# Heads and transitions of a four-layer residual kernel in another order

## What was changed

It changes the order of work in six places. Layer 0 uses four pairs of PSUM banks (0, 2, 4, 6), the LoRA A products four banks of their own, the rest of gate and up the banks 5 and 7, and x0 and xn are laid out in the order PLACE. The W0 matrices are gathered in the order in which the pairs need them, and the identity is added in two stages. For group 0 the matrices A are gathered straight into `raw`, and GpSimd's gathers for group 1 wait for the first down result. T4 is made in the head, in place in x0 after its store, where before it was made from split parts inside the first unit. The activation pieces are loaded in another order between the other loads, and the last block (k = 20) of the first chunk of a group is taken from `upt`, not from DRAM. The S4D tables are made in half steps from ahead of the first down step on, their product comes one block earlier, and the x of group 1 is loaded in two halves.

```diff
+PLACE = (2, 3, 4, 7, 0, 1, 5, 6)
-        DOWN, TDB, RESTB = 5, 3, 4
-        L0_BANKS = (0, 2, 4)
+        DOWN, TDB = 5, 3
+        L0_BANKS = (0, 2, 4, 6, 4, 6, 0, 2)
+        T_BANKS = (0, 2, 4, 6)
+        REST_BANKS = (5, 7)
...
             def gather_a_0(j):
...
+                if j >= 2:
+                    sp.wait_ge(lo_done[i], nth(head(0, j)))
...
-                    sp.dma_start(agu_of[c, :, b * wa:(b + 1) * wa], agu[k]).then_inc(agu_in[j], 16)
+                    sp.dma_start(flat(i, b * wa, (b + 1) * wa), agu[k]).then_inc(agu_in[j], 16)
...
             def begin_down(c):
                 g = c // 2
                 last = unit(g, FULL - 1)
+                sd, sb = of_down(c, DOWN0A_U), of_down(c, DOWN0B_U)
+                sp.wait_ge(down_gathered, (g + 1) * 2 * CB * 32)
                 if c % 2 == 0:
+                    sp.wait_ge(act_stored, 2 * 16 * (last - 1))
+                    sp.wait_ge(pe_step, PE_STEPS * last + P1)
+                    load_act(c, 0)
+                    sp.wait_ge(lo_step, 4 * last + 3 + CREDIT_LO)
+                    load_a_down(c, AD0_U)
+                    sp.wait_ge(pe_step, PE_STEPS * last + P6)
+                    for n in range(1, 4):
+                        load_act(c, n)
                     sp.wait_ge(lo_step, 4 * last + 4 + CREDIT_LO)
-                sp.wait_ge(down_gathered, (g + 1) * 2 * CB * 32)
-                load_a_down(c, AD0_U)
-                s = of_down(c, DOWN0A_U)
-                load_unit(s, down_a_parts(s % 2, 0))
-                if c % 2 == 0:
-
+                    load_unit(sd, down_a_parts(sd % 2, 0))
+                    store_act(g, FULL - 2)
+                    sp.wait_ge(pe_step, PE_STEPS * last + P2)
+                    for n in range(4, 6):
+                        load_act(c, n)
                     sp.wait_ge(act_stored, 2 * 16 * last)
-                    for n, step in enumerate((P1, P6, P6, P6, P2, P2)):
-                        sp.wait_ge(pe_step, PE_STEPS * last + step)
-                        load_act(c, n)
+                    load_act(c, NSPLIT - 1)
+                else:
+                    load_a_down(c, AD0_U)
+                    load_unit(sd, down_a_parts(sd % 2, 0))
                 load_a_down(c, AD1_U)
+                load_a_down(c, AD2_U)
+                load_unit(sb, down_b_parts(c, sb % 2, 0))
                 if c % 2 == 0:
                     store_act(g, FULL - 1)
-                    sp.wait_ge(act_stored, 2 * 16 * (last + 1))
-                    load_act(c, NSPLIT - 1)
-                load_a_down(c, AD2_U)
-                s = of_down(c, DOWN0B_U)
-                load_unit(s, down_b_parts(c, s % 2, 0))
...
-                    elif lb == KB - 2:
+                    elif lb >= KB - 2:
                         sp.wait_ge(kp, 1)
-                        load_x(c // 2 + 1, PAIR_ORDER)
+                        load_x(c // 2 + 1, PAIR_ORDER[0:4] if lb == KB - 2 else PAIR_ORDER[4:])
...
             units_of(0)
+            pool.wait_ge(x1_ready, CREDIT_X1 + 1)
             for c in range(2):
                 for half in range(2):
                     with pool.Fori(0, HB) as b:
                         gather_gate_up(2 + c, half, b)
                         gather_down(2 + c, half, b)
...
+                if c % 2 == 0 and n == NSPLIT - 1:
+                    fn_copy(act_hi[:, k0:k1 - 1, :], split_source(c, k0, k1 - 1))
+                    act.wait_ge(mul_done, unit(c // 2, FULL))
+                    fn_copy(act_hi[:, k1 - 1, :], upt[:, 0, :]).then_inc(act_hi_done, 1)
+                    return
...
-                if begins:
-                    act.wait_ge(t_four, 3 * g + 3)
-                    fn_copy(xs[:, XT4, 0, :, :], sums[XT4][:, :, :]).then_inc(t_hi, 1)
...
+                act.wait_ge(t_four, 4 * g + 4)
+                fn_copy(xs[:, XT4, 0, :, 0:3 * P].rearrange("p k (q m) -> p q k m", m=P), x0[:, 2:5, KH:KB, :])
+                fn_copy(xs[:, XT4, 0, :, 3 * P:], x0[:, 7, KH:KB, :]).then_inc(t_hi, 1)
+                act.wait_ge(t_lo, 4 * g + 4)
                 w_hi(g, 0, 3)
...
                 if c == 1:
-                    for lb in range(1, KB - 2):
+                    for lb in range(1, KB - 3):
                         down(lb, lb % 2)
                     s4d_kernel()
+                    down(KB - 3, 1)
                     down(KB - 2, 0)
...
+            def finish_w0(stage):
+                for g in range(2):
+                    dve.wait_ge(w0_first_in[stage][g], 16 * 4)
+                w = wbd[:, 0:GP, :].rearrange("p (t q) m -> p t q m", t=2)[:, :, 2 * stage:2 * stage + 2, :]
+                tt(w, w, ident[:, :].unsqueeze(1).unsqueeze(1).to_broadcast([P, 2, 2, P]), ALU.add).then_inc(
+                    w0_ready[0], 1)
...
-            def x_fourth(g):
-                for u in (REST_U, RESTL_U):
-                    s = head(g, u)
-                    dve.wait_ge(unit_done[s % 2], nth(s) + 1)
-                high, low = sums[XT4][:, :, :], sum_lo[:, :, :]
-                tt(high, f32(xs[:, X21, 0, :, :]), f32(xs[:, XT2, 0, :, :]), ALU.subtract).then_inc(t_four, 1)
-                tt(low, f32(xs[:, X21, 1, :, :]), f32(xs[:, XT2, 1, :, :]), ALU.subtract).then_inc(t_four, 1)
-                dve.wait_ge(t_four, 3 * g + 2)
-                tt(high, high, low, ALU.add).then_inc(t_four, 1)
+            def x_fourth(g, q):
+                dve.wait_ge(x0_saved[0], 32 * g + 32)
+                dve.wait_ge(t_add, 12 * g + 3 * q + 3)
+                b21 = x0[:, PLACE[q], KH:KB, :]
+                tt(b21, b21, t_tile(XT2, q), ALU.subtract).then_inc(t_four, 1)
...
                 if c == 1:
-                    down_step(0, 0)
                     step_exponents_and_angles()
                     u_angles()
-                    down_step(1, 1)
-                    u_angles_to_turns()
-                    coefficients()
-                    down_step(2, 0)
-                    magnitudes_of_u()
-                    down_step(3, 1)
-                    v_angles()
-                    v_angles_to_turns()
-                    down_step(4, 0)
-                    magnitude_of_v()
-                    down_step(5, 1)
-                    kernel_rows()
+                    down_step(0, 0, u_sines_to_turns, u_cosines_to_turns)
+                    down_step(1, 1, coefficients, magnitudes_of_u)
+                    down_step(2, 0, coefficients_of_u, sum_and_v_angles)
+                    down_step(3, 1, v_to_turns, v_exponents)
+                    down_step(4, 0, magnitude_of_v, None)
+                    down_step(5, 1, kernel_rows)
                     down_step(6, 0)
```

More of the change, by code:

```diff
@@ L137, in build @@
         sums = {n: place(xs_base + (2 * n + 1) * KH * TOK * 4, [(f"sum{n}", [P, KH, TOK], F32)])[0][0]
-                for n in (XT4, XT1, XT3, XT2)}
-        (sum_lo,), _ = place(xs_base + 2 * XT4 * KH * TOK * 4, [("sum_lo", [P, KH, TOK], F32)])
+                for n in (XT1, XT3, XT2)}
         (act_pre_a,), act_base = place(xs_base, [("act_pre_a", [P, AHEAD, TOK], F32)])
@@ L184, in build @@
         consts = sem("consts")
-        w0_first_in = [sem(f"w0_first_in{g}") for g in range(2)]
+        w0_first_in = [[sem(f"w0_first_in{g}_{stage}") for g in range(2)] for stage in range(2)]
         w0_in = sem("w0_in")
@@ L203, in build @@
         x0_done = sem("x0_done")
-        x0_saved = sem("x0_saved")
+        x0_saved = [sem(f"x0_saved{h}") for h in range(2)]
         x0_in = [sem(f"x0_in{i}") for i in range(2)]
@@ L412, in gather_a_0 @@
                 c, half = QUAD_ORDER[j] // 2, QUAD_ORDER[j] % 2
-                for b in range(half * HB, half * HB + HB):
-                    k = sp.value_load(ids[0:1, 1, c * CB + b:c * CB + b + 1], min_val=0, max_val=NLORA - 1)
-                    sp.dma_start(agu_of[c, :, b * wa:(b + 1) * wa], agu[k]).then_inc(agu_in[j], 16)
[L417 to L422, removed]
+                i = head(0, j) % 2
+                if j >= 2:
+                    sp.wait_ge(lo_done[i], nth(head(0, j)))
+                for b in range(HB):
+                    key = c * CB + half * HB + b
+                    k = sp.value_load(ids[0:1, 1, key:key + 1], min_val=0, max_val=NLORA - 1)
+                    sp.dma_start(flat(i, b * wa, (b + 1) * wa), agu[k]).then_inc(agu_in[j], 16)
             def load_x0(c, lb, par):
@@ L437, in head_of @@
                     if g == 0:
-                        if j == 2:
-                            gather_b_first(1)
-                        sp.wait_ge(agu_in[j], HB * 16)
+                        if j >= 2:
+                            gather_a_0(j)
+                        continue
                     i = head(g, j) % 2
@@ L494, in load_act @@
                 k0, k1 = SPLITS[n]
+                if c % 2 == 0:
+                    k1 = min(k1, FULL - 1)
                 sp.dma_start(split_source(c, k0, k1),
@@ L537, in down_of @@
                     return
+                if c % 2 == 0:
```

(180 more changed lines are left out.)

84 lines of the change are left out of this document (35 added, 49 removed).

## The program it belongs to

```python
def reference(x, ...):                       # x: 32 x 64 x 1024, all float32
    x = x + einsum('bct,bcd->bdt', x, W0[condition])          # layer 0, 64 x 64 a batch
    x = x + lora_mlp(x)                                       # layer 1
    x = x + s4d(x)                                            # layer 2, a causal convolution
    x = x + einsum('bct,bcd->bdt', x, W3[subjects]) + bias    # layer 3
    return x

# lora_mlp: H = 1024, F = 2752, rank 16, SCALE = 0.5
    gate = lora_add(x @ W_gate.T, x, A_gate[id], B_gate[id])
    up   = lora_add(x @ W_up.T,   x, A_up[id],   B_up[id])
    act  = silu(gate) * up
    return lora_add(act @ W_down.T, act, A_down[id], B_down[id])
# s4d: K = 2 Re sum_n Ct[h, n] exp(dtA[h, n] l), y = conv(u, K) + D u, masked by length
```

## Baseline

| what | value |
|---|---|
| time, median of 3 runs | 1843.26 us (1842.92 to 1847.82) |
| the profiled execution: its time / its span | 1846.72 us / 1845.2 us |
| TensorE busy | 1712.0 us (93%) |
| VectorE / ScalarE / GpSimd busy | 967.8 us (52%) / 627.9 us (34%) / 451.8 us (24%) |
| chain that ended last | PE 71%, DVE 10%, DMA 8%, issue 3%, ACT 3%, POOL 2% |
| mean granted TensorE clock | 0.975 |
| DMA | 277.97 MB, mean 151 GB/s |

### Its profile

The page is one execution under the profiler, slowest core; times in us unless marked ns, Lnnn a source line. Parts: engine busy times, 40 slices in busy tenths (PEclk is TensorE's granted clock), DMA queues, the critical chain, the costliest instruction groups (busy, mean ns, idle before and its releaser), DMA issues.

```text
span 1845.2 us, 26380 instructions
## 1 busy us (share of the span) xinstructions
PE 1712.0 (93%) x8832; PEld 1460.5 (79%) x8832; DVE 967.8 (52%) x1142; ACT 627.9 (34%) x780; POOL 451.8 (24%) x477
## 2 busy tenths in 40 slices
PE   3889999999966999998889999999988999999998
PEld 3678888888755888777778888888876888879997
DVE  3764445554443226853775444554553244227887
ACT  2532333332332124322533232333232132126665
POOL 3243344333263001000132223322254000002330
PEclk9999999999987999998999999999998999999999
DMA  6533333323378654334512332222355555537754
GB/s 219 214 111 121 127 105 102 113 102 126 109 274 268 194 182 141 111 125 155 176 64 91 104 119 95 91 91 91 98 191 193 185 171 210 195 107 238 239 194 183
DMA packets 145348, 277.97 MB, mean 151 GB/s; under 512 B 25750, under 2 KB 65590, under 8 KB 144278
## 3 DMA queue, kind: packets, MB, share of 16 engines
q1 hardware_dynamic: 119430, 239.26, 39.0%
q0 software_dynamic: 10832, 22.26, 3.8%
q10 hardware_dynamic: 15040, 15.86, 2.5%
HBM read 231.93 MB, written 68.98 MB: 163 GB/s over the span
## 4 chain that ended last, share of the span: by engine, by line
PE 71%; DVE 10%; DMA 8%; issue 3%; ACT 3%; POOL 2%; SPq 2%; POOLq 0%; DVEq 0%; ACTq 0%
PE ps L1166 34%; PE ps L1077 21%; PE ps L1311 5%; PE ps L1101 5%; DMA raw<-in_wgu 4%; PE ps L1308 3%; DMA act<-act_of_chunks 2%; POOL s L666 2%; PE ps L1340 1%; DVE upt L1699 1%; SPq L407 1%; DVE act_lo L1651 1%; PE ps L1325 1%; PE ps L1249 1%; DMA raw<-bd_of_batches 1%
## 5 line engine op out<-in xcount | busy, mean ns | idle before, releaser
L1166 PE MATMUL ps<-xs,whp 128*128 128x512 f32 x2016 | 628.9, 393 | 11.9 <-ACT p1s L797 6.1
L1166 PEld LDWEIGHTS ps<-xs,whp 128*128 128x128 f32 x2016 | 374.2, 189 | 100.7 <-ACT p5s L797 16.9
L1166 PE MATMUL ps<-xs,wlp 128*128 128x512 f32 x1008 | 393.7, 391 | 0.0
L666 POOL TENSOR_TENSOR s<-raw 128x512 f32<-128x512 f32 x84 | 123.7, 1473 | 660.6 <-DMA raw<-in_wgu 575.3
L1077 PE MATMUL ps<-act_hi,whp 128*128 128x512 f32 x672 | 266.2, 396 | 15.3 <-DVE wlp L1775 12.1
L1077 PE MATMUL ps<-act_lo,whp 128*128 128x512 f32 x672 | 264.8, 394 | 0.0
L1077 PE MATMUL ps<-act_hi,wlp 128*128 128x512 f32 x672 | 264.4, 393 | 0.0
L1166 PEld LDWEIGHTS ps<-xs,wlp 128*128 128x128 f32 x1008 | 190.0, 188 | 40.6
L1590 DVE TENSOR_TENSOR wlp<-s,whp 128x1024 fp32r<-128x1024 f32 x84 | 105.5, 1256 | 176.0 <-ACT whp L797 176.0
L999 ACT ACTIVATE whp<-raw 128x1536 fp32r<-128x1536 f32 x56 | 83.1, 1486 | 307.6 <-PE ps L1101 133.1
L1775 DVE TENSOR_TENSOR wlp<-raw,whp 128x1536 fp32r<-128x1536 f32 x56 | 98.4, 1758 | 163.8 <-ACT whp L999 163.5
(11 more groups left out here) (230 smaller groups left out, 2582.6 us busy)
## 6 DMA issues: line engine op xcount, KB each, us to landing
raw<-in_wgu SPq DMA_DIRECT2D x86, 512.0 KB, 4.3
rtoep<-k_dram SPq DMA_DIRECT2D x64, 512.0 KB, 4.4
raw<-in_wd SPq DMA_DIRECT2D x96, 256.0 KB, 3.4
raw<-bgu_of_batches SPq DMA_DIRECT2D x174, 128.0 KB, 4.2
act_of_chunks<-upt SPq DMA_DIRECT2D x84, 256.0 KB, 2.2
raw<-in_wd SPq DMA_DIRECT2D x32, 640.0 KB, 3.8
xn<-in_x SPq DMA_DIRECT2D x16, 512.0 KB, 6.4
x_dram<-x ACTq DMA_DIRECT2D x4, 2048.0 KB, 10.4
```

The costliest lines, as they stand in the source:

```text
L666: return pool.tensor_tensor(dst, a, b, op).then_inc(counted, 1)
L1166: ins = pe.matmul(out, wt[:, w + k, :], xs[:, slot, part, k, :], start=start and k == 0 and n == 0, stop=k == KH - 1 and n == 2, skip_grou ...
```

## On the chip

The edit saved 2.9% of the run time.

The changed kernel takes 1789.42 us (1788.16 to 1796.29, 4 runs) beside 1844.22 us; the ratio is 0.9707, with a 95% interval of 0.9679 to 0.9736. The profiled execution is the slowest of the four: it took 1796.29 us, 6.9 us above the median, and its span is 1794.8 us.

What follows compares the result with a forecast made beforehand. The prediction took TensorE, busy for 93% of the span, as the bound, with gains only where it stands still. Its terms, 22 + 9 + 15 + 18 + 4 - 8 = 60 us, gave 1783 us, range 1755 to 1815 us.

Steps and rivals of the forecast that it cites:

- First transition: Group 0, up projection to first down product: sooner activation pieces, later gathers, last block from SBUF; 22 us won.
- Second transition: The same step of group 1, up projection to first down product, without such gathers: 9 us won.
- x loads ahead of W_down: Second head: W_down's 10.35 us of DMA queued behind eight x loads; putting those behind the weights wins about 15 us.
- T4 (the fourth sum of x) built in the head: Both heads: T4 ready near 930 in the second, instead of summed in the first unit; 9 us won in each.
- the first head started 4 us sooner: Start of the kernel: the first head starts after half of the W0 gathers, 4 us won.
- S4D ahead of the first down step: S4D arithmetic ahead of the first down step, with less TensorE work to cover it: about 5 us lost.
- Late gathers: GpSimd's put-off LoRA gathers share the DMA with W_down: about 3 us lost.
- The forecast's own rival: Late gathers starve W_down loads through chunk 0 while T4 holds VectorE in both heads: near 1860 us; chance of slower 0.05.

## Afterwards

### Why the total was right and its parts were not

The forecast was 60 us less, 1783 us; measured were 1789.42 us, 54.8 us less by the medians. **The main cause is the two transitions from the last gate and up unit to the first down product**: put alone into the kernel before, they take the time to 1799.57 us (ratio 0.9750, 0.9732 to 0.9768, where the whole change has 0.9707). The other steps of the forecast add up to far less than it said, and larger transitions covered for them. By the stages of the two traces, the transitions gave 16 us more than was forecast and 8 us of forecast costs did not come, while the heads (from layer 0 to the second unit of each group) gave 24 us less and the loads of x 8 us less: that the total came out near is luck.

- **First transition, forecast 22 us, measured 32.3 us (64.4 to 32.1).** The forecast counted the transfers that leave the chain of waits: 12.3 us for the last activation block's way through DRAM and about 10 us for sooner loads without GpSimd's LoRA gathers beside them. The runs split it: with these gathers run early again the transition is 14.1 us longer, with the last block stored and loaded again 3.7 us longer. What remains, 14.5 us, is left to the sooner requests and to what the three do together; no run has the new order of requests alone. So the round trip was sized far too large, since it partly hid, and the gathers too small: they were worth 14.1 us there and 4.9 more in the down blocks. The clock moved with the standing time: from 540 to 560 us the granted clock was 0.59 before, and 0.91 after.
- **Second transition, forecast 9 us, measured 16.7 us (47.3 to 30.6), less 1.7 us in the next block.** It has no LoRA gathers. The last block through DRAM costs 7.4 us here, 5.7 with the block behind; the other 9.3 us are left to the sooner requests, for which the forecast of 9 us had little room.
- **x loads ahead of W_down, forecast 15 us, measured 6.9 us.** The step that failed was to take a row of the chain of waits, 10.35 us of loading W_down at 831.94, for standing time. TensorE was running the down block before it until about 841 us and then stood for 4.6 us. The block that waited took 22.1 us and now takes 15.2. No run has the new x loads alone.
- **T4 (the fourth sum of x) built in the head, forecast 9 us in each head, and the first head started 4 us sooner: measured, nothing.** This is where the forecast failed most. The heads are 1.6 and 0.7 us longer in the two traces, which is within what the same head takes from trace to trace: the new first head took 127.9 to 130.7 us in three, the old one 128.5 and 129.1. T4 was worth what was said in the second head alone: leaving it out of the kernel before shortens that head by 9.3 us, and the first by 2.4 us. In the first head TensorE stood for 4.84 us ahead of the T4 product; without T4 that wait goes, but 3.88 us in place of 0.66 are then spent waiting for a copy that stands behind the third unit's weights on ScalarE, and these are asked for only when GpSimd's sixteen LoRA gathers have landed. Building T4 earlier did not make it free: left out of the changed kernel, the heads are 6.0 and 5.7 us shorter. What T4 saved in the second head, 3.6 us, was lost to the new order of the head itself, which without T4 is 4.3 us longer than the old one. In the trace, the load of the first unit's up weights is issued 42.6 us after the last down block's LoRA product, before 39.4 us (42.1 and 39.3 us without T4), as it waits for a split that now stands behind two more groups of sums in VectorE's queue; that part is read, not tested. Layer 0 does start sooner, at 14.7 us in place of 24.5, but ScalarE is busy issuing eight gathers until 25.3 us, and makes the first high part at 25.39 us.
- **S4D ahead of the first down step, forecast 5 us lost, measured 0.2 us gained.** The way to the first block of chunk 1 is as long as before (26.5 and 26.1 us). The next block does take 10.7 us longer (25.9 in place of 15.2), but in three later blocks the standing time fell from 7.0, 1.6 and 4.2 us to 1.8, 0 and 0. The block that now holds the S4D product is counted without it.
- **Late gathers, forecast 3 us lost in the down blocks, measured nothing:** chunk 0 takes 106.6 us in both, with a DMA share of up to 1.00 (in two other traces with late gathers one block takes 1.0 us more).

The forecast's own rival, that the late gathers starve the down weights while T4 holds VectorE and the kernel ends slower, came true in one part alone: T4 stands in VectorE's queue ahead of what the first units need, and costs 6.0 and 5.7 us there. The down weights were not starved.

The wait that the trace names in the new heads, TensorE waiting for ScalarE's copy p1s, is not the limit in the first head. With that copy put ahead of T4 the first units take 5.6 and 6.8 us less, and the units behind them 9.8 and 2.7 us more; the total is 1788.95 us.

So T4 still costs 3.2 to 6.0 us in the new first head, by three traces with it and one without, and 5.7 us in the second. In the first head the last wait is that for the third unit's weights, behind the gathers of LoRA B. T4 moves that wait too: without it the request comes at 111.6 us in place of 117.4. Which part of the second head's own 4.3 us belongs to the later request and which to slower sums of weights stays open.

### What to carry to other kernels

A row in the chain of waits is time on the way to an event, not time that the bounding engine stood: look at that engine's idle time before the instruction that waited, here 4.6 us idle and a slow block behind it where the chain showed 10.35 us of DMA. Bulk transfers that nobody needs yet belong behind the stage that is waiting on DMA: here LoRA gathers for the second group cost 14.1 us ahead of it, and nothing in the changed kernel's down blocks behind it. And work moved ahead in an in-order queue delays all that stands behind it; before counting its wait as won, ask what sets the next stage's inputs, which in the first head here was a queue of gathers on another engine, itself behind sums that the moved work delayed.

### What the runs showed of the hardware

GpSimd's sums of weights take 1.28 us each when VectorE runs no subtraction of two SBUF tensors beside them; beside such subtractions in the second head of the changed kernel they take 2.15 to 3.31 us, and a subtraction that meets a sum already under way 3.37 us, in place of 2.29 for one that began ahead of the sums (timeline of the changed kernel):

```profile
871.52 2.25 POOL L682 TENSOR_TENSOR s<-raw 128x512 f32<-128x512 f32 x1 [71.36 <-DMA raw<-in_wgu]
873.84 2.15 POOL L682 TENSOR_TENSOR s<-s,raw 128x512 f32<-128x512 f32 x1
875.95 3.31 POOL L682 TENSOR_TENSOR s<-raw 128x512 f32<-128x512 f32 x1
...
894.07 1.28 POOL L682 TENSOR_TENSOR s<-raw 128x512 f32<-128x512 f32 x1 [12.58 <-DMA raw<-in_wgu]
```

```profile
870.33 2.29 DVE L1646 TENSOR_TENSOR xs<-sum,xs 128x2048 fp32r<-128x2048 f32 x1
...
874.77 3.37 DVE L1646 TENSOR_TENSOR xs<-sum,xs 128x2048 fp32r<-128x2048 f32 x1
```

All of these read two operands from SBUF. By the Trainium skill, "SBUF — State Buffer", section "Who interferes with whom", a VectorE instruction with two SBUF inputs contends with a GpSimd instruction that reads SBUF. The trace agrees, 1.28 us alone and up to 3.31 us together. So it matters where such work of the two engines meets: the four sums of the first unit took 10.0 us here and 6.2 us in the kernel before. The change moved the meeting and did not remove it, for the next unit's sums took 11.3 us in the kernel before, beside T4, and 6.1 us here.

The other surprise is the price of standing. In the kernel before, the 63 products that follow TensorE's 4.6 us of standing take 16.60 us, and the 63 products of a block without one take 14.31 us. The granted clock goes with it: it is 0.83 in the stretch of 20 us with the standing and the slow block, part of it at the lower of the two levels (1.2 and 2.4 GHz), and 1.00 from 580 to 600 us of the changed kernel, where TensorE does not stand. Kernel before, its chain of waits and that stretch:

```profile
845.80 16.60 PE ps L1077 x63
```

```profile
840.00:860.00 20.00, 15.42 (x62) 12.47 (x61) 5.32 (x5) 4.12 (x4) 0.00 (x0) 0.83 0.47 149
```

Kernel after, a block without standing:

```profile
569.30 14.31 PE ps L1116 x63
```
